# End of the attention, router and last units: layer norm and router tiles behind the projection, outputs finished tile by tile

**Profiler page.** How to read it: one execution, slowest core, us unless ns; L and a number is a source line. 1 busy time by engine, 2 the same in 40 slices (tenths; PEclk the granted TensorE clock), 3 DMA queues, 4 the chain that set the end, 5 groups by cost and what they waited for, 6 DMA issues and landing times. The chain is left out here.

```text
span 1947.5 us, 40454 instructions
## 1 busy us (share of the span) xinstructions
PE 1817.5 (93%) x13200; PEld 1106.3 (57%) x13200; DVE 1394.1 (72%) x3026; ACT 1010.1 (52%) x2030; POOL 392.7 (20%) x610
## 2 busy tenths in 40 slices
PE   6987999999999999989977999999999999999995
PEld 3434555455554555456444444787878787864442
DVE  4878887778787777977536354677777777767786
ACT  5535766076643666256423333566666666553331
POOL 0000000000000000022103731233333333315530
PEclk8998999999999999999988999999999999999997
DMA  9932434133322323110023854678787878857755
GB/s 358 396 105 41 98 55 84 37 78 64 58 63 67 63 55 67 57 49 0 0 77 131 303 180 155 239 284 288 280 283 282 289 279 287 279 201 242 257 184 184
DMA packets 218632, 316.62 MB, mean 163 GB/s; under 512 B 135592, under 2 KB 137128, under 8 KB 211376
## 3 DMA queue, kind: packets, MB, share of 16 engines
q1 hardware_dynamic: 194480, 174.98, 30.2%
q0 software_dynamic: 24064, 140.52, 20.1%
HBM read 216.87 MB, written 67.13 MB: 146 GB/s over the span
## 5 line engine op out<-in xcount | busy, mean ns | idle before, releaser
L1952 PE MATMUL fb<-tiles,wp 128*128 128x256 f16 (+3 forms) x3456 | 331.4, 255 | 12.8 <-DVE rhf L1755 11.0
L1952 PEld LDWEIGHTS fb<-tiles,wp 128*128 128x128 f16 (+1 forms) x3456 | 298.6, 106 | 40.7 <-DVE rhf L1755 17.9
L1892 PE MATMUL fb<-wide,wp 128*128 128x512 f16 x1056 | 239.4, 384 | 5.0 <-DVE wp L1682 5.0
L1682 DVE SCALAR_TENSOR_TENSOR wp<-raw,wp 128x2816 f16<-128x2816 f32 (+1 forms) x92 | 203.1, 2208 | 51.6 <-ACT wp L1483 51.6
L550 ACT ACTIVATE probs<-probs,nmx 128x512 f32<-128x512 f32 (+3 forms) x256 | 140.6, 550 | 101.8 <-DVE nmx L824 101.8
L392 POOL TENSOR_SCALAR erec<-erec 128x1 f32<-128x1 f32 x192 | 36.8, 192 | 741.5 <-DVE erec L815 741.5
L1892 PEld LDWEIGHTS fb<-wide,wp 128*128 128x128 f16 x1056 | 104.3, 99 | 132.8 <-issue 6.3
L912 PE MATMUL PJ<-hT,wide 128*128 128x512 f16 x768 | 177.2, 381 | 0.6 <-DVE wide L630 0.6
L912 PE MATMUL PJ<-hT,wq 128*128 128x512 f16 x768 | 176.2, 379 | 0.0
L1483 ACT ACTIVATE wp<-raw 128x2816 f16<-128x2816 f32 (+1 forms) x92 | 167.6, 1822 | 13.8 <-DMA raw<-in_w13s 13.8
L1968 PE MATMUL fb<-wp,rhp 128*128 128x512 f16 (+3 forms) x864 | 165.4, 346 | 3.5 <-DVE wp L1687 3.5
(11 more groups left out here) (257 smaller groups left out, 2974.2 us busy)
## 6 DMA issues: line engine op xcount, KB each, us to landing
raw<-in_w13s SPq DMA_DIRECT2D x44, 512.0 KB, 4.4
sorted_scratch<-zrow SPq DMA_DIRECT2D x20, 1024.0 KB, 13.4
tiles<-sorted_scratch SPq DMA_DIRECT2D x32, 512.0 KB, 4.3
expert_scratch<-yb SPq DMA_DIRECT2D x32, 512.0 KB, 3.4
raw<-in_w2s SPq DMA_DIRECT2D x44, 256.0 KB, 2.8
xt<-in_x SPq DMA_DIRECT2D x20, 256.0 KB, 4.0
oT<-in_wqi SPq DMA_DIRECT2D x4, 1024.0 KB, 7.8
wo<-in_wmod SPq DMA_DIRECT2D x4, 1024.0 KB, 10.6
```

Source lines behind the costliest of these rows:

```text
L1682: dve.scalar_tensor_tensor(out=wp13[:, slot, LO, 0:width], in0=raw13[:, slot, 0:width], scalar=SW, in1=wp13[:, slot, HI, 0:width], op0=ALU ...
L1892: ins = pe.matmul(bank[slot][:], wp13[:, wslot_, a, a0:a0 + P], hT[:, c, k, blk(b)], start=(i == 0), stop=(i == 11))
L1952: ins = pe.matmul(HB[ct][0:m, g, 0:w], wp13[:, u, a, a0:a0 + m], xT[:, u, c * KT + k, 0:w], start=(n == 0), stop=(n == 11))
```

**Starting point.**

- time, median of 3 runs (range): 1959.94 us (1958.2 to 1960.05)
- profiled execution: 1949.23 us, its span 1947.5 us
- TensorE busy, matmuls: 1817.5 us (93%)
- VectorE busy: 1394.1 us (72%)
- ScalarE busy: 1010.1 us (52%)
- GpSimd busy: 392.7 us (20%)
- granted TensorE clock, mean: 0.977
- attention block: to about 1015 us
- units of sequences 0 and 1: about 1055 to 1220 us
- expert steps: about 1220 to 1750 us
- units of sequences 2 and 3, outputs: about 1750 us to the end

**Computes.**

```python
x = x + ga * attention(layernorm(x) * (1 + ca) + sa)
h = layernorm(x) * (1 + cb) + sb
shared = silu_and_mul(h @ shared_gate_up_w.T) @ shared_down_w.T
shared = shared * sigmoid(h @ sgate_w.T)
p = softmax(h @ gate_w.T)              # 16 experts
topk_w, topk_ids = top_k(p, 4)
for e in range(16):                    # only the chosen tokens count
    sparse += coef(e) * (silu_and_mul(h @ w13[e].T) @ w2[e].T)
x = x + gb * (shared + sparse)
```

**Patch.** At the end of the attention each tile of the last sequence goes through residual, layer norm, transposes, affine and split by itself, behind the projection of the next tile, and the router's products of tiles 0 to 14 run in the attention block, on weights loaded and split there; the last tile's open the second block. The first slice of the shared weights is loaded and split in the attention block too.

```diff
-            def ln_sd(b):
-                for t in range(TT):
+            def router_hi():
+
+                act.wait_ge(s["c_in"], 48)
+                act.activation(router.id16, ident[:], ACT.Copy)
+                act.activation(router.gw[:, HI], router.graw, ACT.Copy, scale=SW).then_inc(s["w_hi"], 1)
+                act.activation(router.wp[:, HI], router.raw, ACT.Copy, scale=SW).then_inc(s["w_hi"], 1)
+
+            def last_tile(t):
+
+                n = KT * (LNS - 1) + t
+                act.wait_ge(s["lnT_mm"], n + 1)
+                act.wait_ge(s["ln_lo"], n - 1)
+                for k in range(KT):
+                    ins = act.activation(rl[:, t % 2, k * P:(k + 1) * P], LNB[t][:, k * P:(k + 1) * P], ACT.Identity,
+                                         bias=modS[:, 2, k, B - 1:B], scale=modS[:, 3, k, B - 1:B])
+                ins.then_inc(s["ln_aff"], 1)
+                act.wait_ge(s["ln_aff"], n + 1)
+                act.activation(wide_tile(HI, t), rl[:, t % 2, :].rearrange("p (k s) -> p k s", k=KT), ACT.Copy).then_inc(s["ln_hi"], 1)
...
+            for t in range(TT):
+                ln_sd(LNS - 1, (t,))
+                last_tile(t)
...
-                residual(bs)
-            ln_norm(LNS - 1)
-            ln_lo(LNS - 1)
+                if do_idx:
+                    residual(bs)
+            for t in range(TT):
+                residual(B - 1, (t,))
+                ln_norm(LNS - 1, (t,))
+                if t > 0:
+                    last_tile(t - 1)
+            last_tile(TT - 1)
...
+            def last_tile(t):
+
+                pe.wait_ge(s["ln_aff"], KT * (LNS - 1))
+                pe.wait_ge(s["xn_ok"], TT * (LNS - 1) + t + 1)
+                for k in range(KT):
+                    ins = pe.transpose(LNB[t][:, tok(k)], xr[:, t, tok(k)], ident[:])
+                ins.then_inc(s["lnT_mm"], 1)
+
+            def router_tiles(tiles):
+
+                for n in tiles:
+                    if n == 0:
+                        pe.wait_ge(s["w_lo"], NCH + 2)
+                        pe.wait_ge(s["wo_t"], TT * (B - 1) + 1)
+                    if n >= NT - TT:
+                        pe.wait_ge(s["ln_lo"], KT * (LNS - 1) + n - (NT - TT) + 1)
+                    router.logits(pe, wide, n)
...
+                    if not do_idx and tiles[0] > 0:
+                        last_tile(tiles[0] - 1)
+            router_tiles(range(11))
+            last_tile(TT - 1)
+            router_tiles(range(11, NT - 1))
```

```diff
+            def take_ranks():
+                act.wait_ge(s["rank_mm"], 1)
+                act.activation(lg.rearrange("p n e -> p (n e)"), KB[:, 0:NT * (E_ + 1)], ACT.Copy).then_inc(s["rank_ok"], 1)
...
-            shared13(0, 0, 0)
+            act.sem_inc(s["w13_hi"])
             router_exp()
             shared13(0, 1, 1)
-            for b in range(B):
-                back(b)
-            for b in (0, 1):
-                units(act, lambda j, u, b=b: unit(b, j, u))
+            back(0)
+            back(1)
+            unit(0, 0, 0)
+            take_ranks()
+            back(2)
+            back(3)
+            units(act, lambda j, u: unit(0, j, u), 1)
+            units(act, lambda j, u: unit(1, j, u))
...
+            def steps_of_experts():
 
                 dve.wait_ge(s["const_ok"], 1)
                 link(dve.tensor_scalar(lower[:], lower[:], 0.0, None, ALU.is_ge))
-                dve.wait_ge(s["rank_mm"], 1)
-                ranks = KB[:, 0:NT * E_].rearrange("p (n e) -> p n e", n=NT)
...
+            def first_rows():
...
+            def places():
...
+            dve.sem_inc(s["w13_lo"])
             router_logits()
-            shared13(0, 0, 0)
             router_top()
-            shared13(0, 1, 1)
             back(0)
             back(1)
-            positions()
+            shared13(0, 1, 1)
+            unit(0, 0, 0)
             back(2)
             back(3)
-            units(dve, lambda j, u: unit(0, j, u, step_experts if at(j, J - 2) else None))
+
+            def beside(j):
+                if at(j, 1):
+                    return steps_of_experts
+                if at(j, 2):
+                    return first_rows
+                if at(j, 3):
+                    return places
+                return step_experts if at(j, J - 2) else None
+
+            units(dve, lambda j, u: unit(0, j, u, beside(j)), 1)
...
-            router()
+            router.logits(pe, hT, NT - 1).then_inc(s["rt_mm"], 1)
             gate_up(0, 0, 0)
             back(0)
             back(1)
+            gate_up(0, 1, 1)
             ranks()
-            gate_up(0, 1, 1)
             back(2)
             back(3)
             pe.wait_ge(s["back_a"], NT // 2)
```

```diff
+        DONE_IN = (2, 3, 4, 5, 6, 7, 8, 9, 14, 15, 16, 17, 18, 19, 20, 21)
+        GATE_AT = (2, 5, 10, 13)
...
+            def load_tile(n):
+                if n < TT:
+                    sp.wait_ge(s["u_mm"], 1)
+                W(sp, out_st[n % TT], 16 * (n // TT))
+                sp.dma_start(xt[:, n % TT, :], x2_d[n]).then_inc(xt_in[n % TT], 16)
+
+            def store_tile(n):
+                sp.wait_ge(s["fin_ok"], n + 1)
+                sp.dma_start(out_d[n // TT, tok(n % TT), :], xt[:, n % TT, :]).then_inc(out_st[n % TT], 16)
+
+            for g in range(2, 2 * J):
+                b, j = 2 + g // J, g % J
+                load_shared(b, j, j % 2)
+                if g in GATE_AT:
+                    load_gate(GATE_AT.index(g))
+                for n in range(NT - TT):
+                    if DONE_IN[n] == g - 3:
+                        store_tile(n)
+                for n in range(NT):
+                    if DONE_IN[n] == g:
+                        load_tile(n)
...
+            def finish(n):
+
+                b, t = divmod(n, TT)
                 dve.wait_ge(gb_in[b % 2], 16 * (b // 2 + 1))
-                dve.wait_ge(s["comb"], TOPE * NT)
+                dve.wait_ge(s["comb"], TOPE * (n + 1))
+                dve.tensor_tensor(racc[:, n, :], racc[:, n, :], gbB[:, b % 2, :], ALU.mult).then_inc(s["fin_t"], 1)
+                dve.wait_ge(s["fin_t"], n + 1)
+                dve.wait_ge(xt_in[t], 16 * (b + 1))
+                dve.tensor_tensor(xt[:, t, :], xt[:, t, :], racc[:, n, :], ALU.add).then_inc(s["fin_ok" if b < B - 1 else "fin_x"], 1)
...
+            def finish_late():
+
+                def add(t):
+                    dve.wait_ge(s["sh_ev"], NT - TT + t + 1)
+                    dve.tensor_tensor(xt[:, t, :], xt[:, t, :], racc[:, NT - TT + t, :], ALU.add).then_inc(s["fin_ok"], 1)
+
+                dve.wait_ge(s["fin_x"], TT)
                 for t in range(TT):
...
+                    dve.wait_ge(s["late_mm"], t + 1)
+                    n = NT - TT + t
+                    dve.scalar_tensor_tensor(out=racc[:, n, :], in0=YB[t][:], scalar=sig[:, n:n + 1],
+                                             in1=gbB[:, (B - 1) % 2, :], op0=ALU.mult, op1=ALU.mult).then_inc(s["sh_ev"], 1)
+                    if t > 0:
+                        add(t - 1)
+                add(TT - 1)
...
+            def late(g):
+                if g == 0:
+                    weights_of_places(range(2, TOPE))
+                    dve.wait_ge(s["racc_ok"], 1)
+                elif g < J:
+                    combine(g - 1, (g - 1) % 2)
+                elif J < g <= NT + 1:
+                    combine(g - 2, g % 2)
+                for n in range(NT):
+                    if DONE_IN[n] == g:
+                        finish(n)
+
+            for g in range(2 * J):
+                unit(2 + g // J, g % J, g % J % 2, lambda g=g: late(g))
+            finish_late()
...
                                         start=at(j, 0) and i == 0, stop=at(j, J - 1) and i == 2)
-                ins.then_inc(s["dn_mm"], 1)
+                    if b == B - 1 and at(j, J - 1):
+                        ins.then_inc(s["late_mm"], 1)
+                if not (b == B - 1 and at(j, J - 1)):
+                    ins.then_inc(s["dn_mm"], 1)
 
             def unit(b, j, u):
```

More of the change, by code:

```diff
@@ L57, with __init__, logits @@
 SCALE = float(HD) ** -0.5 / (SQ * SQ)
+class Router:
+    def __init__(self, small, early, mid, gate_d, w13s_d):
+        self.small, self.early, self.bank = small, early, mid
+        self.gate_d, self.w13s_d = gate_d, w13s_d
+        n = KT * (E_ + 1)
+        self.graw = small[:, 0:n].rearrange("p (k e) -> p k e", k=KT)
+        self.gw = small[:, n:2 * n].bitcast(F16).rearrange("p (a k e) -> p a k e", a=2, k=KT)
+        self.id16 = small[:, 2 * n:2 * n + P // 2].bitcast(F16)
+        self.rest = 2 * n + P // 2
+        half = KT * S
+        self.raw = early[:, 0:half].bitcast(F32)
+        self.wp = early[:, half:2 * half].rearrange("p (a n) -> p a n", a=2)
+    def logits(self, pe, wide, n):
+        i = 0
+        for k in range(KT):
+            for a, c in PASSES:
+                ins = pe.matmul(self.bank[:, n * (E_ + 1):(n + 1) * (E_ + 1)], wide[:, a, k, n * P:(n + 1) * P],
```

(192 more changed lines are left out.)

4 lines of the change are left out of this document (removed).

**Forecast.** Two places set the end: GpSimd's scatter before sequence 1's first down product, and the outputs behind TensorE's last products. 1959.9 + 10.5 lost at the front - 16.5 gained at the tail gave about 1954 us, range 1944 to 1962.

**Effect.** The kernel now needs 0.62% less time.

The changed kernel took 1943.05 us (median of 7 runs, 1938.82 to 1946.91), the kernel before 1951.71 us (7 runs, the three of the table above among them, 1948.97 to 1960.05). The measured ratio is 0.9938, 95% interval 0.9914 to 0.9962 (the two medians alone give 0.9956): a gain of about half a percent, small but clear of the spread. Timed again beside ten further runs of the kernel before, it was 0.995 (0.9933 to 0.9967), about 9.6 us.

The account below looks back on a forecast made before the run.

Parts of the forecast that it names:

- 1959.9 + 10.5 - 16.5: Whole kernel: starting time, plus about 10.5 us lost at the front, minus 16.5 gained at the tail, about 1954 us.
- 19 us from the stretch behind the units: Kernel's end: with outputs finished earlier it ends at 1928.5 instead of 1947.5 us, 19 gained.
- 2.5 back for fuller vector units: Tail: VectorE's units get 1.3 us more in a 7.8 us unit already busy 6.1, so 2.5 taken off.
- 1.5, 3.5 and 2.7 us: Behind the last products: about 1.5 us of waits, 3.5 of last additions and 2.7 of the last store.
- a last product at 1922: Tail: three gate-ups and five downs left after 1893.4, at 5.19 and 2.6 us, 28.6 us, run to 1922.
- the router ends 11 us earlier: Attention's end: with the norm tile by tile the router is done near 1011.5 us instead of 1022.9.
- 8 for the scatter's start: Front: places wait for unit 3, about 48 us behind the router, so GpSimd's scatter starts at 1060, 8 us later.
- 2.5 for the restart: Front: TensorE, out of work 30 us before the scatter ends, restarts slowly; a half-clock gate-up takes 7.71 us against 5.19.

**Why the prediction was right in its mechanism and wrong in its numbers.**

The forecast was 1954 us in a range of 1944 to 1962, from 1959.9 + 10.5 - 16.5; measured were 1943.05 us, just below the range.

**Main cause of the outcome.** The end of the kernel sets the gain. With outputs finished tile by tile beside the last units instead of behind them, and all else as before, the kernel took 1935.64 us against 1951.37, 15.7 us less. The new front (norm and router tile by tile, places beside units 1 to 3) gives back about half: alone it took 1959.2 us, 7.8 more. Both together came to 0.995 of the time before, 9.6 us less in the repeated timing.

**The end: mechanism right, size partly by luck.** The forecast took 19 us from the stretch behind the units and gave 2.5 back for fuller vector units. Measured from the first down product of sequence 3, the end came 19.4 us sooner, and the stretch from the first expert product up to there took 2.2 us more (2.9 to 3.6 in three other traces with the new outputs). But the 19 is a slip: the forecast's own 1.5, 3.5 and 2.7 us behind a last product at 1922 end at 1929.7 and not 1928.5, a gain of 17.8. In the trace 6.1 us and not 7.7 followed the last product, so the slip and the over-sizing nearly cancelled. The 2.5 was a guess too, as the forecast's own figures (6.1 + 1.3 us of vector work in a unit of 7.8) leave the unit room. VectorE's rows from one unit after the change to the opening of the next (start us, us, engine, line, operation) show what happened:

```profile
1780.14 0.69 DVE L1795 SCALAR_TENSOR_TENSOR wp<-raw,wp 128x512 f16<-128x512 f32 x1
...
1784.22 3.11 DVE L1883 SCALAR_TENSOR_TENSOR racc<-tiles,ck,racc 128x512 f32<-128x512 f32 x4
1787.24 0.68 DVE L1891 TENSOR_TENSOR racc<-racc,gbB 128x512 f32<-128x512 f32 x1
1787.96 0.69 DVE L1894 TENSOR_TENSOR early<-early,racc 128x512 f32<-128x512 f32 x1
1788.57 0.68 DVE L1795 SCALAR_TENSOR_TENSOR wp<-raw,wp 128x512 f16<-128x512 f32 x1
```

Line 1795 opens each unit: with the multiplication and the addition of a finished tile (lines 1891 and 1894) a unit takes 8.43 us on VectorE, while TensorE needs 7.77 for its products. VectorE falls back by some 0.7 us a unit, and little of that reached TensorE. Up to the first down product of sequence 3 it waited three times for VectorE's `hp`, 2.0 us in all:

```profile
1842.32 0.81 PE L2008 MATMUL mid<-wp,hp 128*128 128x512 f16 x3 [0.43 <-DVE hp L1838]
...
1850.75 0.81 PE L2008 MATMUL mid<-wp,hp 128*128 128x512 f16 x3 [0.49 <-DVE hp L1838]
...
1859.77 0.81 PE L2008 MATMUL mid<-wp,hp 128*128 128x512 f16 x3 [1.09 <-DVE hp L1838]
```

**The front: mechanism right, size too large.** The forecast said that the router ends 11 us earlier, that the scatter nevertheless starts 8 us later because the places now wait for unit 3, that the scatter still ends last, and that TensorE idles about 30 us and restarts at half clock: 10.5 us lost. Counted from the first mask of the indexer, early in the attention, where both programs still do the same, the router ended 11.1 us earlier, the scatter started 9.9 us later, TensorE stood still for 27.2 us, and 7.7 us were lost up to the first expert product. With the three parts of the places put one behind the other and nothing else changed, the kernel took 1929.92 us against 1941.75, so the late places are the cause of the loss: in a row they take 8.5 us, beside the three units 18.9 us passed from their first instruction to their last. In that kernel the scatter started 5.3 us earlier than before the change.

The sum of the front was 8 for the scatter's start and 2.5 for the restart. The traces give 9.9, less 3.6, plus 1.4. The forecast kept the scatter and the wait behind it at their length of before, but from its first transfer to the first down product they took 88.9 us instead of 92.6: the last landing took 2.70 us instead of 5.31, and the issue of the transfers before it 82.6 instead of 83.6. With TensorE's units at rest the scatter was alone and moved 210 GB/s; before, scatter and weight loads together had moved 184 to 351 GB/s in windows of 5 us between 1105 and 1135 us. And the restart cost 1.4 us, not 2.5, as only one down product ran longer; the gate-up product behind it took its usual 5.18. The Trainium skill, "TensorE: Matmul & The Clock Gate", section "What's actually happening", has the two rates at 1.2 and 2.4 GHz; the granted clock of 0.50 in the idle stretch agrees.

**The step that failed: the base of the sum, and with it the size of the front's loss.** The forecast took its difference of 6 us from 1959.94 us, the median of the three runs at hand, although the profiled execution from which every term came had itself taken 1949.23 us. In the comparison the kernel before had a median of 1951.71 us, in ten later runs one of 1951.37. Of the 10.9 us between forecast and measurement 8.2 come from the base; the other 2.7 are about what the front was sized too large, 10.5 instead of 7.7. With either put right alone, the sum gives 1945.7 or 1951.1 us, inside the range; it took both to leave it. What makes executions of one kernel differ so stays open. In the ten later runs the mean granted clock falls as the time grows, from 0.977 at 1948.8 us to 0.973 at 1956.1, and the first mask, reached between 154.3 and 157.7 us, accounts for some 3 us.

**What to carry to other kernels.**

Work that only fills gaps of the busiest engine may stand on another chain: the places are 8.5 us of small vector instructions, and hiding them beside three units delayed by some 15 us the 64 scatter transfers that everything else waits for. Put back in one piece they turned a front that cost 7.8 us into one that gains: that kernel is 5.7 us faster than the one with only the new outputs. Before spreading such work, follow its result to the next wait that ends last; if that is a long serial stretch on another engine, give it its input first. Outputs that don't depend on the last products belong ahead of them as long as the engine that finishes them can fall back for a few units before the busiest one waits for it: here VectorE's units took 8.43 us against TensorE's 7.77, and TensorE waited 2.0 us in all. And a difference read from a trace is added to a time of the same executions, or given as a ratio.

**What the runs showed of the hardware.**

The scatter's pace hardly depended on what ran beside it: from the first to the last of its 64 transfers passed 83.6 us beside TensorE's units and their loads, and 82.6 with TensorE, VectorE and ScalarE idle for its last quarter. Its last landing went with the loads in flight: 5.31 us in the kernel before and 6.11 in the one with only the new outputs, both with weight loads beside it, 2.70 after the change and 2.71 with the places in one piece, both without. The Trainium skill, "DMA: Bandwidth & Descriptors", section "Latency and other measured facts", says that a lighter load on the memory makes a transfer's fixed cost smaller; these rows agree in direction.
